# Conditioning and attention in one block: late conditioning units in the first batch's heads, batches written out, dense pieces moved

### What does this kernel compute?

```python
tp = (silu(time_emb) @ Wt + bt)[:, None, :]
shift_msa, scale_msa, gate_msa, shift_mlp, scale_mlp, gate_mlp = split(tp, 6)
h = layernorm(x, g1, be1) * (1.0 + scale_msa) + shift_msa
h = attention(h, Wqkv, bqkv, Wproj, bproj)       # softmax(q k^T / sqrt(32)) v, 16 heads
x = x + gate_msa * h
h = layernorm(x, g2, be2) * (1.0 + scale_mlp) + shift_mlp
x = x + gate_mlp * (gelu(h @ W1 + b1) @ W2 + b2)
# second layer: emb = silu(t) @ ada_w + ada_b and silu(t) @ ffada_w + ffada_b,
# then two gated MLP branches under a mask and a gated feed-forward part
```

### Which lines change?

`prologue` is gone. `attention` itself computes the first site's shift and scale, folds them into the biases of q, k and v, and splits the attention weights while the first tile's projections run. The output bias and the ten other conditioning units (one gate of the first site, and all nine units of the other three) are `late_units`: two half pieces each in heads 0 to 3 of batch 0, through `bg`, with two staging tiles. Batch 0 has no projections of a zeroed tile any more. The loop over batches is written out, and a head's last three products with v run in the first steps of the next batch's first head. Pieces start at steps 0, 3, 6 (three of them), 3, 6 (two) or 3 (one), and in steps 3 and 7 the dense piece comes ahead of the scores; in step 6, as in step 5 before, the scores for the maxima come behind the products with v.

```diff
+    first_stage = [o_rows[:, 0:KC], o_rows[:, KC:2 * KC], p32[:, 0:2].rearrange("p i c n -> p (i c) n")]
+    ada_first = [p32[:, 2:4].rearrange("p i c n -> p (i c) n"), xr4[:]]
+    late_units = [("att", U_PROJ)] + [("ada", u) for u in range(2, 12)]
+    late_stage = [ada_stage[:], xr4[:]]
...
+    late_places = {h: [("a", d) for d in range(3 * h, min(3 * h + 3, len(late_units)))] for h in range(4)}
+    p_places = {1: [("p", 0), ("p", 1), ("p", 2)], 2: [("p", 3), ("p", 4), ("p", 5)], 3: [("p", 6), ("p", 7)]}
+    STARTS = {1: (3,), 2: (3, 6), 3: (0, 3, 6)}
+    for b in range(NB):
+        places = {**(p_places if b else late_places), **(later if b + 1 < NB else {})}
+        mine = {}
+        for h in range(H):
+            if (h == 0 and b) or (h == 4 and b + 1 < NB):
+                for r in range(8):
+                    mine[h, r] = (("o" if h == 0 else "x", r // 4, r % 4), 0, 1)
+            elif h in places:
+                for at, task in zip((0, 3) if h == H - 1 else STARTS[len(places[h])], places[h]):
+                    for part in range(2):
+                        mine[h, at + part] = (task, part, 2)
...
         def _(sp):
+            def after_late(d):
+                kind, u = late_units[d]
+                sp.wait_ge(ada_done, d + 1)
...
+                if d + 2 < len(late_units):
+                    load_late(d + 2)
...
+            def window(b):
...
                     if h + NST - 1 < H or not last:
                         ...
                         load_stacks(h + NST - 1)
...
+                    if b == 0:
+                        for _, d in late_places.get(h, ()):
+                            after_late(d)
+                        if h == 4:
+                            sp.wait_ge(bias_out, 3 * 16)
+                            sp.wait_ge(gates_out, 7 * 16)
...
         def _(pe):
+            def per_batch_columns(out, w, rhs, chunks):
+                for m in chunks:
+                    for kc in range(KC):
+                        mm = nc.tensor.matmul(out[:, m, :], w[:, kc, m * P:(m + 1) * P], rhs[:, kc, :],
+                                              start=(kc == 0), stop=(kc == KC - 1))
+                return mm
+
+            def late_piece(d, part):
+                kind, u = late_units[d]
+                w = late_stage[d % 2]
+                if part == 0:
+                    pe.wait_ge(late_in[d % 2], 16 * (d // 2 + 1))
+                halves = range(2 * part, 2 * part + 2)
+                if kind == "ada" and u % 3 < 2:
+                    return per_batch_columns(bg_vec[:, 0], w, sil, halves)
+                for kc in halves:
+                    mm = nc.tensor.matmul(bg[0:NB, :], (bv4 if kind == "att" else sil)[:, kc, :], w[:, kc, :],
+                                          start=(kc == 0), stop=(kc == KC - 1))
+                return mm
...
-            def window(b, last):
+            def window(b):
+                last = b == NB - 1
                 for h in range(H):
                     for r in range(8):
                         step = max_step(h, r, last)
-                        if step and r != ROW_AT:
+                        late_step = r in (ROW_AT, ROW_AT + 1)
+                        first = r % 4 == LAG and (h, r) in dense[b]
+                        if first:
+                            dense_piece(b, h, r)
+                        if step and not late_step:
                             scores_for_max(b, *step)
                         scores_for_exp(b, h, 2 * r)
                         scores_for_exp(b, h, 2 * r + 1)
                         if r >= LAG:
                             use_pair(b, h, r - LAG)
                         elif h:
                             use_pair(b, h - 1, r - LAG + 8)
+                        elif b:
+                            use_pair(b - 1, H - 1, r - LAG + 8)
                         if r == ROW_AT and (h + 1 < H or not last):
                             row_of_maxima(b, h + 1)
-                        if step and r == ROW_AT:
+                        if step and late_step:
                             scores_for_max(b, *step)
-                        if (h, r) in dense and not (last and h >= 4):
+                        if (h, r) in dense[b] and not first:
                             dense_piece(b, h, r)
-                for r in range(8 - LAG, 8):
-                    use_pair(b, H - 1, r)
...
+            pe.wait_ge(sil_done, 1)
+            for u in range(2):
+                pe.wait_ge(ada_in[u], 16)
+                mm = per_batch_columns(bg_vec[:, u], ada_first[u], sil, range(KC))
+            mm.then_inc(vec_full, 1)
+            pe.wait_ge(vec_done, 1)
+            for u in range(3):
+                pe.wait_ge(att_in[u], 16)
+                mm = per_batch_columns(fold[:, KC * u:KC * (u + 1)], first_stage[u], t["ln_b"][:, 0, :, 0:NB], range(KC))
+            mm.then_inc(fold_full, 1)
...
-            with pe.Fori(0, NB - 1) as b:
-                window(b, False)
-            window(NB - 1, True)
+            for b in range(NB):
+                window(b)
+            for r in range(8 - LAG, 8):
+                use_pair(NB - 1, H - 1, r)
...
         def _(act):
+            nc.scalar.activation(sil[:], condT[:], ACT.Silu).then_inc(sil_done, 1)
+            normalise_x(0, 0, range(TG))
+            high_of_unit(0, first_stage[0], att_in[0])
+            act.wait_ge(fold_done, 1)
             norm_vectors(0)
...
+                    if u == 0 and n == KC - 1:
+                        high_of_unit(1, first_stage[1], att_in[1])
+                        high_of_unit(2, first_stage[2], att_in[2])
+                        normalise_x(0, 1, range(TG))
+                    if u == 0 and n == KC:
+                        high_of_unit(U_PROJ, late_stage[0], late_in[0])
```

More of the change, by code:

```diff
@@ L302, in sem @@
         return ctx.enter_context(nc.semaphore(name))
-    xt = t["xt"]
-    xr = [sb(f"xr{i}", [P, D], F32) for i in range(4)]
+    wa_hi = sb("wa_hi", [P, N_ATT_UNITS, KC, D], F16)
+    wa_lo = sb("wa_lo", [P, N_ATT_UNITS, KC, D], BF16)
+    xt = [sb(f"xt{u}", [P, TG, D], F32) for u in range(NT)]
+    xr4 = sb("xr", [P, KC, D], F32)
+    xr = [xr4[:, i] for i in range(4)]
+    ada_stage = sb("ada_stage", [P, KC, D], F32)
     stats = sb("stats", [P, NT, TG, 6], F32)
@@ L319, in attention @@
     k_st = [sb(f"k_st{e}", [P, L], F16) for e in range(NST)]
-    p32 = [sb(f"p32_{i}", [P, 2, TILE], F32) for i in range(RING)]
+    p32 = sb("p32", [P, RING, 2, TILE], F32)
     p_lo = [sb(f"p_lo{i}", [P, 2, TILE], F16) for i in range(RING)]
@@ L328, in attention @@
     gate = sb("gate_att", [P, D], F32)
-    gated = [sb(f"gated{i}", [P, D], F32) for i in range(2)]
+    gated2 = sb("gated", [P, 2, D], F32)
+    gated = [gated2[:, i] for i in range(2)]
     waited = sb("waited", [P, 1], F32)
+    seeds = sb("seeds", [P, 16], F32)
     ln_a = sb("ln_a_att", [P, KC], F32)
     qk_bias = sb("qk_bias_att", [P, 2 * KC], F32)
+    condT = sb("condT", [P, KC, NB], F32)
+    sil = sb("sil", [P, KC, NB], F32)
+    vec = sb("vec", [P, 2, KC, NB], F32)
+    one_plus = sb("one_plus", [P, KC, NB], F32)
+    bv4 = sb("bv4", [P, KC, NB], F32)
+    mask_u8 = sb("mask_u8", [P, NB * GPB], U8)
+    ada_rows = sb("ada_rows", [NB, 3, D], F32)
     s_max = [ctx.enter_context(nc.psum_tensor(f"s_max{i}", [P, 2, TILE], F32)) for i in range(2)]
@@ L339, in work @@
+    late_stage = [ada_stage[:], xr4[:]]
+    bias_parts = [gate[0:NB, 0:D // 2].bitcast(BF16), gate[0:NB, D // 2:D].bitcast(BF16), bias3[:]]
     def work(i):
         return s_max[i // 2][:, i % 2, :]
-    places = {1: [("p", 0), ("p", 1), ("p", 2)], 2: [("p", 3), ("p", 4), ("p", 5)], 3: [("p", 6), ("p", 7)],
[6 rows of a table removed]
-    dense = {}
-    order = []
-    for h in range(H):
-        for r in range(8):
-            if h in (0, 4):
-                dense[h, r] = (("o" if h == 0 else "x", r // 4, r % 4), 0, 1)
-            elif h in places and r % 3 < 2 and r // 3 < len(places[h]):
-                dense[h, r] = (places[h][r // 3], r % 3, 2)
-            if (h, r) in dense and dense[h, r][1] == 0:
-                order.append(dense[h, r][0])
@@ L366, in attention @@
-    NBG = len(order)
-    bg_at = {task: n for n, task in enumerate(order)}
-    split_order = [task for task in order if task[0] != "p"]
-    NSP = len(split_order)
-    sp_at = {task: n for n, task in enumerate(split_order)}
-    assert NBG == 48 and NSP == 40
+    later = {5: [("qk", 0, 0), ("qk", 4, 0), ("qk", 0, 1)], 6: [("qk", 4, 1), ("qk", 1, 0), ("qk", 5, 0)],
[5 rows of a table added]
+    late_places = {h: [("a", d) for d in range(3 * h, min(3 * h + 3, len(late_units)))] for h in range(4)}
+    p_places = {1: [("p", 0), ("p", 1), ("p", 2)], 2: [("p", 3), ("p", 4), ("p", 5)], 3: [("p", 6), ("p", 7)]}
@@ new lines, in attention @@
+    STARTS = {1: (3,), 2: (3, 6), 3: (0, 3, 6)}
+    dense, order, bg_at, sp_at = [], [], {}, {}
+    for b in range(NB):
[9 more added lines that the diff above has]
```

(301 more changed lines are left out.)

326 lines of the change are left out of this document (75 added, 251 removed), and 11 rows, old and new, of tables (later, places).

### What does the profiler show before the change?

The page is one execution under the profiler, slowest core; times in us unless marked ns, Lnnn a source line. Parts: engine busy times, 40 slices in busy tenths (PEclk is TensorE's granted clock), DMA queues, the critical chain, the costliest instruction groups (busy, mean ns, idle before and its releaser), DMA issues. The chain is left out here.

```text
span 2868.8 us, 52095 instructions
## 1 busy us (share of the span) xinstructions
PE 2649.4 (92%) x19584; PEld 1388.4 (48%) x19584; DVE 1706.0 (59%) x2472; ACT 999.5 (35%) x1727; POOL 1192.5 (42%) x800
## 2 busy tenths in 40 slices
PE   8789899899989899988769999999999999999997
PEld 6444455455545555544424444444444444444443
DVE  2238777687768777788457466444653456533654
ACT  1124655555545655556434112111211112211121
POOL 0106887687768787899720111001210012100310
PEclk7698999999999999999889999999999999999999
DMA  7003100210022100221043100100011000010001
GB/s 266 2 16 107 35 24 24 82 60 24 24 67 66 28 24 24 74 61 29 6 168 127 59 8 24 50 1 8 1 37 38 1 8 8 30 37 1 8 8 66
DMA packets 49900, 124.39 MB, mean 43 GB/s; under 512 B 10268, under 2 KB 10411, under 8 KB 44228
## 3 DMA queue, kind: packets, MB, share of 16 engines
q1 hardware_dynamic: 48616, 120.74, 12.9%
q10 hardware_dynamic: 1024, 0.13, 0.0%
HBM read 74.40 MB, written 21.07 MB: 33 GB/s over the span
## 5 line engine op out<-in xcount | busy, mean ns | idle before, releaser
L895 POOL TENSOR_TENSOR p_lo<-p 128x1024 f16<-128x1024 f32 x448 | 856.8, 1926 | 317.8 <-ACT p L816 317.3
L816 ACT ACTIVATE p<-s_exp 128x512 f32<-128x512 f32 x1024 | 562.3, 595 | 426.5 <-PE s_exp L647 405.4
L972 DVE TENSOR_REDUCE neg_max<-s_max 128x1 bf16<-128x1024 f32 x512 | 617.1, 1217 | 147.7 <-PE s_max L630 140.6
L1285 ACT ACTIVATE fr<-hid,cols 128x512 f32<-128x512 f32 x256 | 176.0, 688 | 967.1 <-PE hid L1235 965.2
L1336 POOL TENSOR_TENSOR frstd<-fvar_eps,minus_half 128x4 f32<-128x4 f32 x25 | 25.5, 1022 | 1073.4 <-DVE fvar_eps L1398 1073.4
L1368 DVE CAST a_hi<-fr 128x512 f16<-128x512 f32 x256 | 123.2, 481 | 565.8 <-ACT fr L1285 563.3
L1235 PE MATMUL hid<-fh_hi,wf_hi 128*128 128x512 f16 x1024 | 388.8, 380 | 6.6 <-DVE fh_lo L1370 6.6
L1235 PE MATMUL hid<-fh_lo,wf_hi 128*128 128x512 bf16 x1024 | 388.8, 380 | 0.0
L1235 PE MATMUL hid<-fh_hi,wf_lo 128*128 128x512 f16 x1024 | 388.6, 380 | 0.0
L1250 PE MATMUL acc<-wf_hi,a_hi 128*128 128x512 f16 x1024 | 388.1, 379 | 0.0
L1250 PE MATMUL acc<-wf_lo,a_hi 128*128 128x512 bf16 x1024 | 388.1, 379 | 0.0
(11 more groups left out here) (181 smaller groups left out, 3209.5 us busy)
## 6 DMA issues: line engine op xcount, KB each, us to landing
stage<-in_ada SPq DMA_DIRECT2D x12, 1024.0 KB, 5.7
xr<-in_x SPq DMA_DIRECT2D x40, 256.0 KB, 3.2
x_dram<-xr SPq DMA_DIRECT2D x40, 256.0 KB, 2.4
fx<-x_dram SPq DMA_DIRECT2D x10, 1024.0 KB, 4.8
fgates<-in_w SPq DMA_DIRECT2D x10, 1024.0 KB, 4.9
xt<-in_x SPq DMA_DIRECT2D x8, 1024.0 KB, 9.1
q_st<-qk_hi SPq DMA_DIRECT2D x128, 64.0 KB, 2.0
k_st<-qk_hi SPq DMA_DIRECT2D x128, 64.0 KB, 2.0
```

The costliest lines, as they stand in the source:

```text
L816: nc.scalar.activation(p32[r % RING][:, i % 2, :], s_exp[i % 2][:], ACT.Exp, scale=SCALE).then_inc(exp_done, 1)
L895: nc.gpsimd.tensor_tensor(p_lo[r % RING][:].rearrange("p c n -> p (c n)"), flat, flat.bitcast(BF16)[:, 1::2], ALU.subtract).then_inc(lo_po ...
L972: nc.vector.tensor_reduce(neg_max[:, e, i:i + 1], s_max[(SM_USES * h + i) % 2][:], AX_XY, ALU.max, negate=True).then_inc(sm_free, 1)
L1285: nc.scalar.activation(r32[n % 4][:], src, func, bias=bias, scale=scale).then_inc(r32_full, 1)
```

### How fast was the old version?

| | |
|---|---|
| median of 3 runs | 2873.55 us (2865.07 to 2874.27) |
| profiled execution | 2870.75 us, span 2868.8 us |
| granted TensorE clock, mean | 0.965 of full |
| busy: TensorE, VectorE, GpSimd, ScalarE | 2649.4, 1706.0, 1192.5, 999.5 us |

### What happened to the run time?

Faster: a run takes 2.6% less time than it did.

The changed kernel takes 2798.22 us (median of 4, 2792.73 to 2800.62) against 2872.55 us: ratio 0.9743, 95% interval 0.972 to 0.9767. That is 74 us less, where 108 had been forecast.

What follows compares the result with a forecast made beforehand. The prediction took TensorE to set the pace where the change acts, idle before the first projection and close to full behind it. Its terms summed as -74 + 15 - 24 - 25 = -108, so 2765 us, range 2725 to 2805.

Steps and rivals of the forecast that it cites:

- The start: Head of the program: attention's projections start near 53 us instead of 131.00, allowing 4 us for weight splits: -74 us.
- Batch ends: Between batches: the written-out loop removes three waits, together 20.7 us, and the drained pipeline, estimated at 4: -24 us.
- Units against zeroed tile: Batch 0's heads: moved conditioning units and bias row add 45 us, dropped projections and transposes save 30: net +15 us.
- Dense piece ahead of the scores: Heads: the piece fills reciprocal waits, counted at 20 of 48.5 us, plus 5 for the later score: -25 us.
- The way to a slower kernel that had been feared: SyncE's waits starve first heads, written-out code stalls engines: 0.27 us in each of 512 steps, +138, 2903 us; chance 0.03.

### Why was the prediction right about the direction, and 34 us too hopeful?

The kernel became 74 us faster (2872.55 to 2798.22). The largest entry is the start: the first exponential begins 80.8 us earlier, at 145.6 instead of 226.4 us. Most of the shortfall against the forecast has one cause: transposes put ahead of the scores cost 29 us, for with them alone put back behind the kernel took 2768.81 us.

Moving the conditioning units into the heads is worth only 18 to 21 us of the gain. With the units computed ahead inside the same block, the start was 65.1 us longer, batch 0's heads 0 to 3 were 47.0 us shorter, and the kernel took 2818.97 us, 21 more. The rest of the gain needs no move; it is read from the stretches of the profiles, and no run takes it apart further. Against the kernel before, the run with the units ahead has a start shorter by 15.7 us (226.4 to 210.7), and its heads 0 to 3, which hold neither units nor projections of a zeroed tile, are 17.3 us shorter (78.7 to 61.4). The batches written out, with the pipeline carried across, save 25.0 us at their three ends, and the other 50 heads give 22.2. Another 3.7 us, behind the last head, go with the granted clock and not with the code: it was 0.81 there instead of 0.73, and a run of the changed kernel with other work in batch 0's first heads alone, at 0.73 there, took 62.1 us, near the 62.5 of the kernel before. Of all that, 27.3 us is lost again in seven heads.

Term by term:

- **The start** was put at -74 and measured -80.8. The projections began at 49.56 us; 4 us allowed for weight splits beside them were not needed.
- **Batch ends** were put at -24, as three idle stretches of 7 us between batches and 4 us of drained pipeline, and measured -25.0. The sum came out by luck. Only two of the three stretches lay between batches (7.00 and 6.91 us), and these went away; the third, ahead of the first head, is still there with 6.94 us. The other 11 us are left for the drained pipeline: the three ends took 29.1, 29.1 and 21.3 us before and 18.2 each after, so even the one without an idle stretch gained 3.1.
- **Units against zeroed tile** was put at +15, as 45 for the units less 30 for the projections that go, and measured +29.7. The 45 came out at 47.0. The 30 did not, for only 17.3 came back. Work of TensorE had been counted as time, but a head without dense work does not end sooner than GpSimd lets it: in these heads without units and without projections GpSimd was busy 59.59 of 61.40 us, TensorE 51.22. The 45, meant at the full clock, was right by luck. At the full clock the units' matmuls come to 38.7 us by their paces (0.43 us for one of 512 columns, 0.112 for one of four). With the column units in the form of row units, 37.8 us by the same paces, heads 0 to 3 cost 35.8 us above the bare 61.4. The other 11.2 us go with the clock: granted 0.78 in these heads with the column units, 0.93 without. That nothing else in the form costs time is argued from the paces, not shown.
- **Dense piece ahead of the scores**, with the later score, was put at -25 and measured +5.1 (27.3 - 22.2). This is the step that failed. The forecast looked only at the wait that a piece would fill, not at the wait of the piece itself. In head 0 of batches 1 to 3 and head 4 of batches 0 to 2 every step has a transpose through the one PSUM tile; moved to the front of steps 3 and 7, it follows the transpose of the step before directly. TensorE then idles up to 1.7 us for ScalarE's 0.69 and VectorE's 0.75 us, and as the scores stand behind, ScalarE idles 3.27 and GpSimd 2.71 us after it. With only these transposes put back, these six heads fell from 135.1 to 108.5 us (111.5 before the change) and the kernel took 2768.81 us, 29 less than the change as it was made. The seventh head of that entry, head 4 of the last batch, has no dense piece: its 3.7 us more stayed, with a cause that is open. In the other heads the step works: with all pieces behind, the kernel took 2817.96 us, 49 more than with the transposes alone behind. Against the kernel before it yields less, for the rest of the change costs 15.6 us in heads 5 to 14 of the first three batches: the new starts (step 3 for a single piece), the later score and the written-out loop together. The later score did end TensorE's wait for the row of maxima, 15.4 us before, but a wait for VectorE's low part of the exponentials grew from 1.4 to 13.3 us.

With what was measured, the sum is -80.8 + 29.7 - 25.0 + 5.1 - 3.7 = -74.7 in the profiled executions.

The way to a slower kernel that had been feared, starved first heads and 0.27 us of stalls a step from written-out code, did not come. In batch 0's first heads TensorE waited once for VectorE's maxima (3.9 us) and once for the row of maxima to land (1.6 us), never for a stack load. Stalls of that size are not seen either: the 50 other heads, most of them written out now, got 22.2 us shorter. The 0.27 us stands in no run.

On the clock, the Trainium skill's page "TensorE: Matmul & The Clock Gate", Part 1, gives 426.7 and 215.7 ns from start to start of matmuls of 512 columns at the two levels. The timeline of the changed kernel agrees: 0.43 us (89.35 to 89.78) at a granted clock of 0.50 and 0.22 us (55.33 to 55.55) at 1.00. The page also says that "the default state is throttled, and activity releases the throttle". Here TensorE was recorded as busy 17.10 of 17.10 us (200.6 to 217.7) at a granted clock of 0.50, that is at 1.2 GHz, with column units in that stretch; with row units it was busy 17.10 us of the same stretch too, at 1.00. These two rows do not show the rule: the same busy time stood at either level.

### What carries over to other kernels?

Before a unit of work is moved ahead in an in-order engine, look at what it waits for itself: a piece through a single buffer needs other work between it and the piece before. When work is taken out of or put into a stage, price it against the next engine's floor in that stage (here GpSimd's 14.7 us a head), not by the engine's own durations. And work moved out of the start wins only the difference between what leaves the start and what it costs where it lands: 65.1 against 47.0 us here.

### What was not expected of the hardware?

The granted clock fell to half seven times within and just behind batch 0's first heads (47.7 us in all between 159.6 and 265.5), where the kernel before kept the full clock throughout its heads 0 to 3 but the first 4 us. Float32 matmuls of four columns with a weight load each were the form that went with it. Eight matmuls of 512 columns in the place of 32 such ones cost about the same at the full clock (8 x 0.43 against 32 x 0.112 us, from start to start) and left it at 0.93.
